# Grouped attention: the queries of heads 4 to 7 biased in one VectorE pass and split on POOL

**Profiler page.** The page is one execution under the profiler, slowest core; times in us unless marked ns, Lnnn a source line. Parts: engine busy times, 40 slices in busy tenths (PEclk is TensorE's granted clock), DMA queues, the critical chain, the costliest instruction groups (busy, mean ns, idle before and its releaser), DMA issues.

```text
span 171.3 us, 3541 instructions; the slowest of 8 cores (167.7 to 171.3 us)
## 1 busy us (share of the span) xinstructions
PE 150.1 (88%) x1212; PEld 137.4 (80%) x1212; DVE 110.4 (64%) x308; ACT 107.1 (63%) x294; POOL 76.6 (45%) x78
## 2 busy tenths in 40 slices
PE   0398989999999999999889999999879798899970
PEld 0278989999999988999779998999659596587640
DVE  0246879779779776656877688677250169778442
ACT  2126694696696686263676867765276449999710
POOL 0054093562652858936096569200049896000001
PEclk9999999999999999999999999999999888678885
DMA  4999968999684599505995124694000000000000
GB/s 125 255 280 329 266 234 264 290 312 332 222 289 122 204 279 239 190 0 129 261 336 170 65 85 101 119 275 161 0 0 4 0 2 0 0 6 0 0 4 31
DMA packets 8657, 25.60 MB, mean 149 GB/s; under 512 B 1088, under 2 KB 1344, under 8 KB 8384
## 3 DMA queue, kind: packets, MB, share of 16 engines
q1 hardware_dynamic: 8496, 25.11, 49.1%
q10 hardware_dynamic: 144, 0.28, 0.9%
HBM read 25.25 MB, written 0.13 MB: 148 GB/s over the span
## 4 chain that ended last, share of the span: by engine, by line
PE 55%; ACT 15%; DMA 12%; DVE 9%; issue 4%; POOL 3%; POOLq 0%; SPq 0%; ACTq 0%; DVEq 0%
ACT wqo_ring L630 5%; PE Ob L985 5%; PE Qb L951 4%; DMA wqo_ring<-wo_dram 4%; DMA wkv_ring<-wkv_dram 4%; DMA first<-first_dram 4%; DVE prob L679 3%; PE PTb L974 3%; PE Kb L893 3%; PE Kb L895 3%; PE Kb L894 3%; PE Vb L893 3%; PE Vb L895 2%; PE Vb L894 2%; POOL wkvl L360 2%
## 5 line engine op out<-in xcount | busy, mean ns | idle before, releaser
L360 POOL TENSOR_TENSOR wkvl<-wkv_ring,wkvh 128x1024 fp32r<-128x1024 f32 (+1 forms) x15 | 34.5, 2301 | 40.2 <-ACT wkvh L500 32.8
L538 ACT ACTIVATE prob<-Sb,nmax 128x257 f32<-128x257 f32 x32 | 14.9, 472 | 12.2 <-DVE nmax L671 12.1
L484 ACT ACTIVATE keys_hi<-Kb 128x512 fp32r<-128x512 f32 x16 | 9.6, 599 | 17.7 <-PE Kb L895 14.5
L679 DVE TENSOR_SCALAR prob<-prob,rsum 128x256 f32<-128x256 f32 x32 | 19.7, 656 | 0.6
L893 PE MATMUL Kb<-cTh,wkvl 128*128 128x256 f32 x60 | 17.5, 292 | 1.0 <-POOL wkvl L360 0.9
L985 PE MATMUL Ob<-PT,values 128*128 128x128 f32 x128 | 17.3, 278 | 0.8 <-ACT PT L546 0.8
L893 PE MATMUL Vb<-wkvh,cTl 128*128 128x256 f32 x60 | 17.9, 299 | 0.0
L951 PE MATMUL Qb<-hT,wqo_ring 128*128 128x128 f32 x128 | 16.9, 275 | 0.6 <-ACT hT L551 0.6
L378 POOL TENSOR_TENSOR rstd<-rstd,minus_half 128x1 f32<-128x1 f32 x4 | 3.0, 748 | 31.1 <-DVE rstd L716 31.1
L894 PE MATMUL Kb<-cTl,wkvh 128*128 128x256 f32 x60 | 16.9, 281 | 0.0
L895 PE MATMUL Kb<-cTh,wkvh 128*128 128x256 f32 x60 | 16.9, 281 | 0.0
(11 more groups left out here) (154 smaller groups left out, 430.6 us busy)
## 6 DMA issues: line engine op xcount, KB each, us to landing
wkv_ring<-wkv_dram SPq DMA_DIRECT2D x13, 768.0 KB, 6.7
wqo_ring<-wq_dram SPq DMA_DIRECT2D x16, 256.0 KB, 6.8
wqo_ring<-wo_dram SPq DMA_DIRECT2D x16, 256.0 KB, 6.0
wkv_ring<-w_dram SPq DMA_DIRECT2D x2, 1024.0 KB, 9.8
wkv_ring<-wkv_dram SPq DMA_DIRECT2D x4, 256.0 KB, 7.5
wkv_ring<-wkv_dram SPq DMA_DIRECT2D x2, 512.0 KB, 10.0
rows<-rows_dram SPq DMA_DIRECT2D x1, 832.0 KB, 8.6
gw<-gw_dram SPq DMA_DIRECT2D x1, 640.0 KB, 7.5
```

Of the source, the lines that this page charges most:

```text
L360: pool.tensor_tensor(wkvl[i][:, part], wkv[J % RAW_KV][:, part], wkvh[i][:, part].bitcast(F32), ALU.subtract).then_inc(wkv_lo, 1)
L538: act.activation(prob[:, h, :], Sb[h][:, 0:T1], ACT.Exp, bias=nmax[:, h:h + 1], accum_out=sums[:, h:h + 1]).then_inc(exp_done, 1)
L679: ins = dve.tensor_scalar(prob[:, h, 0:S], prob[:, h, 0:S], rsum[:, h:h + 1], None, ALU.mult)
```

**Old kernel.**

| what | value |
|---|---|
| median of 3 runs | 172.85 us (172.61 to 174.04) |
| the profiled execution | 173.11 us |
| its slowest core (4): span | 171.3 us |
| spans of the 8 cores | 167.7 to 171.3 us |
| busy, share of the span: TensorE / VectorE / ScalarE / POOL | 88% / 64% / 63% / 45% |

**Computes.**

```python
# x (B=4, l=256, 256) from the layers before; ctx_2048 (4, 256, 256)
q = x @ Wq + bq                     # 32 heads of 8: 8 key heads, 4 query heads on each
k = ctx @ Wk + bk                   # 8 key heads of 8
v = ctx @ Wv + bv
scores = einsum('bkgld,bksd->bkgls', q, k) / sqrt(8) + mask
attn = softmax(scores)
out = einsum('bkgls,bksd->bkgld', attn, v)
x = out @ Wo + bo + x
return layer_norm(x) * gamma + beta
```

**Change tried.** The evictions and subtractions of heads 4 to 7 are gone. VectorE adds the bias to all four heads in one pass from `Ob` into a free part of `values`; POOL makes the rounded copy and the remainder from there. TensorE waits for these before the scores of head 4, and for VectorE's pass alone before it overwrites `Ob`.

```diff
+        q_rest = values_flat[:, 0:4 * Q].rearrange("p (k q) -> p k q", k=4)
...
             for k in range(4, KVH):
                 key_blocks(k)
+
+            pool.wait_ge(rest_sum, 1)
+            pool.tensor_copy(QT[:, 4:KVH, :], q_rest).then_inc(rest_hi, 1)
+            pool.wait_ge(rest_hi, 1)
+            lower = slice(P // 2, P)
+            pool.tensor_tensor(QT[lower, 4:KVH, :], q_rest[lower], QT[lower, 4:KVH, :].bitcast(F32),
+                               ALU.subtract).then_inc(rest_lo, 1)
...
                 if k < KVH:
                     grouped_exps(k)
-                if k == 0:
-                    for j in range(4, KVH):
-                        grouped_query_hi(j)
...
             mask_and_max(1)
+            dve.wait_ge(gq_done, query_place(KVH - 1)[2])
+            dve.tensor_tensor(q_rest, Ob[:, :].rearrange("p (k q) -> p k q", k=4),
+                              over_columns(cols[:, C_GQ + 4:C_GQ + KVH], 4, Q), ALU.add).then_inc(rest_sum, 1)
             for k in range(KVH):
                 if k + 2 < KVH:
                     mask_and_max(k + 2)
-                if k == 0:
-                    for j in range(4, KVH):
-                        grouped_query_lo(j)
...
                 pe.wait_ge(kp_ready, k + 1)
-                pe.wait_ge(gq_lo, k + 1)
+                if k < 4:
+                    pe.wait_ge(gq_lo, k + 1)
+                else:
+                    pe.wait_ge(rest_lo, 1)
...
                 if k == 1:
 
-                    pe.wait_ge(gq_lo, KVH)
+                    pe.wait_ge(rest_sum, 1)
                     pe.wait_ge(vz_ready, TC * NA)
```

More of the change, by code:

```diff
@@ L216, in build @@
         gq_done, gq_hi, gq_lo = sem("gq_done"), sem("gq_hi"), sem("gq_lo")
+        rest_sum, rest_hi, rest_lo = sem("rest_sum"), sem("rest_hi"), sem("rest_lo")
         g_scored, g_masked, g_exp, g_turned = sem("g_scored"), sem("g_masked"), sem("g_exp"), sem("g_turned")
```

**Predicted.** The prediction took ScalarE to set the pace in the grouped attention. From 172.85 us it took off 1.14 us of evictions and gave back 0.2 us in TensorE's waits: 171.9 us, range 171.1 to 172.9.

**Effect.** New time over old: 0.9943, so faster.

| what | before | after |
|---|---|---|
| median of 14 executions | 172.81 us | 171.95 us |
| ratio (95% interval) | | 0.9943 (0.9923 to 0.9963) |
| the profiled execution | 173.11 us | 172.24 us |
| span of its slowest core | 171.3 us (core 4) | 170.5 us (core 1) |
| grouped stage, cores at full TensorE clock | 31.04 to 31.07 us | 30.03 to 30.11 us |

The ratio is worth 0.98 us (172.81 x 0.0057), with the interval from 0.64 to 1.33 us.

What follows compares the result with a forecast made beforehand.

Steps and rivals of the forecast that it cites:

- ScalarE sets the pace and the evictions are on its path: Grouped attention: ScalarE has hardly a gap up to the last head, so removing four evictions at 142.71 saves 1.14 us.
- Giving back 0.2 us in TensorE's waits: Grouped attention: 0.2 us of the saving lost to waits of TensorE, which also stands in the chain between 146.4 and 150.8.
- VectorE's one pass takes 0.69 us and the masks behind it come in time: Ahead of head 2's masks: a 0.69 us copy as measure; masks end near 145.1, first half near 144.4, ScalarE wanting about 145.2.
- VectorE is no part of the gain: VectorE at 144.48: 1.17 us of work removed, but the forecast sum subtracted only ScalarE's 1.14 us.
- POOL's pair: Rounding copy and subtraction on POOL, free at 144.15: 0.8 us estimated for rounding 512 columns, 1.41 us for a 128x512 subtraction.
- The slack at TensorE: Ahead of head 4's scores: low parts ready near 146.5, TensorE wanting them near 147.6, about 1 us of slack.
- The danger named: POOL's pair above about 4.5 us holds head 4's scores, then transposes ScalarE needs, ending slower; at 4.9 us, 173.3 us.

**Why the prediction was right.**

The main cause is settled: the four ScalarE evictions, 1.02 us, stood in the middle of a list that sets the pace of the grouped stage (from TensorE's transpose of x into `Qb` to the last VectorE pass), and taking them off shortens the stage by the same amount, 31.05 to 30.03 us on cores at full TensorE clock. With ScalarE evictions of the same kind put back into the changed kernel the stage is 31.04 or 31.05 us again; with only these evictions taken out of the kernel before it is 30.04 us. The total moved by 0.98 us (0.64 to 1.33), the step that this predicts: 171.95 us against 171.9 us forecast.

Point by point:

- ScalarE sets the pace and the evictions are on its path: right. The term was 1.14 us, from the slowest core in the profile (core 4), where ScalarE had to wait for TensorE's projection just ahead of them and all of their time counted. At full clock they are as long (1.12 us from the first start to the last end), but start while the instruction ahead is still ending, and take 1.02 us of the chain. The Trainium skill, in "ScalarE: Activation LUTs", section "What ACT_TABLE_LOAD costs", gives about 387 ns for such an instruction and an overlap of 93 ns back to back: an estimate from it is 1.18 us for the four. The trace has 0.37 us for one alone, but 1.02 us of the chain for the four, and that is what the stage lost.
- Giving back 0.2 us in TensorE's waits: wrong, nothing was given back. The step that failed was to read TensorE's place in the chain as a feature of the kernel. It was one of a stretch at low clock on that core: its transposes, value sums and scores stood in the chain from 146.43 to 150.75, and its granted clock (the share of full speed that TensorE gets) was 0.50 for most of that time. On core 1, at full clock, the chain of the same kernel has ScalarE alone from 140.11 to 160.84, and on core 5, at an even 0.81, from 142.29 to 160.57. The two errors, 0.12 us too much removed and 0.2 us too much given back, nearly cancelled; that the forecast came within 0.05 us is in part luck.
- VectorE's one pass takes 0.69 us and the masks behind it come in time: right, 0.69 us measured, and ScalarE's exponentials of head 2 start with no wait. That VectorE is no part of the gain is also right: without its relief, with the ScalarE evictions alone left out, the stage at full clock is as short (30.04 us). But it has little room behind head 2's masks. Its 1.17 us of subtractions put back there, on top of the pass, lengthened the stage by 0.44 us at full clock, and by 1.3 to 1.6 us on the cores whose clock fell.
- POOL's pair: I had 0.8 and at most 1.41 us, measured 0.61 and 1.28 us. The slack at TensorE was given as 1 us; it is 0.5 us (low parts ready at 147.63, wanted at 148.14). The low parts of the queries, which POOL makes, were not late (10.16 us behind the transpose into `Qb`, forecast 10.6 us); TensorE wanted them earlier than forecast, since that time was read from the core with the low clock. Counted the same way, head 4's scores started at 12.8 us on core 4 before the change (148.73 less 135.92), but at 11.6 us on core 1 (147.86 less 136.30). The danger named, that a long pair holds head 4's scores and through them ScalarE, is a real path but a soft one: with POOL's pair done twice the low parts came 2.02 us later and the stage grew by 0.36 us, since TensorE's transposes end 1.09 us ahead of the eviction that wants them (149.53 and 150.62 in the changed kernel). The forecast had the gain used up when POOL needs 4.5 us. In that run the doubled work took 3.99 us from its first start (145.88) to its last end (149.87), 0.65 us of the gain were left (30.40 against 31.05 us) and ScalarE was waiting for it already. If each further microsecond costs one, the point lies at about 4.6 us; that is an estimate, and no run went there.

A second effect was not in the prediction. TensorE's granted clock falls to 0.50 for some 3 us on some cores of some executions, after its waits near head 1's transposes. It can be counted by the mean clock of a core over an execution. Each profiled core with a mean under 0.9885 had such a stretch, and no core above it did, save two kinds: core 5 in the kernel before (0.957) had an even 0.81 instead, and core 4 (0.947) had both. Cores with a mean near 0.95 are therefore left out of the count; there are none or two in each count. So counted the clock fell on 97 of 232 cores in the kernel before, and on none of 102 in the changed one. Another 22 of the 232 have a mean of 0.989 or 0.990, which is not clearly on either side.

In the kernel before this was nearly free: the core that ended last was one of them in 12 of 29 executions, no more than their share, with a median of 173.85 us against 173.87 us for the other 17, and two profiled cores with it took 31.05 and 31.23 us for the stage against 31.05. So it is not where the 0.98 us came from. With the ScalarE evictions left out but VectorE's subtractions in their old place it fell on 12 of 78 cores and cost 0.65 us of the stage on each of the two that the traces show. The counts for before and after are from two series of runs, so the size of that difference is less sure than its direction. In the series of the 97, the changed kernel with POOL's pair done twice had it on none of 64 cores.

**What to carry to other kernels.**

When one engine's list has no gap through a stage, an instruction taken out of it is worth its full share of the chain (here 1.02 us), and moving it to other engines costs nothing as long as their results arrive in time: with the queries' work moved to VectorE and POOL the stage took 30.03 us, and with ScalarE's evictions simply left out 30.04 us. Before pricing such a step, compare the chain on several cores: a core with a stretch at low TensorE clock shows terms and waits that the others do not have. And be careful with work put just ahead of where another engine feeds TensorE: with 1.17 us of it there, TensorE waited 1.22 us more, and the cores whose clock then fell lost 0.9 to 1.2 us on top.

**What the runs showed of the hardware.**

TensorE's clock fell behind waits of 2.0 us in one piece, and behind waits of 0.98 and 0.61 us. How often it fell differed with the waits near head 1's transposes:

| kernel | TensorE's waits there | cores with a low stretch |
|---|---|---|
| before | 2.00 us | 97 of 232 |
| changed, ScalarE evictions put back | 1.99 us | 32 of 78 |
| changed, VectorE subtractions put back | 0.98 and 1.22 us, 0.6 us of work between | 32 of 78 |
| before, ScalarE evictions left out | 0.98 and 0.61 us, 0.6 us of work between | 12 of 78 |
| changed | 0.98 us | 0 of 102 |
| changed, POOL's pair twice | 0.98 and 1.58 us, about 1.7 us of work between | 0 of 64 |

The waits are from cores at full clock. The counts go by the mean clock of a core, as said above, without the cores with a mean near 0.95. On core 0 of the kernel before the granted clock was 0.50 from 145 to 148 us, the lower of its two levels (1.2 GHz of 2.4), and where the clock had fallen two 512-column matmuls took 1.22 us instead of 0.73. The sentence "the default state is throttled, and activity releases the throttle" stands in the Trainium skill, in "TensorE: Matmul & The Clock Gate", section "What's actually happening". The traces agree with it in part: within this stage the clock fell behind waits, and the kernels with one wait of 2 us, or with two waits close together, had most of the falls. But the sum of the waits does not order them: 0.98 and 1.58 us with 1.7 us of work between had none. Equal waits in the same kernel gave a fall on one core and none on another (0.98 and 1.22 us: granted clock 0.56 on core 2, 1.00 on core 1), and no run shows what decides which core pays.

POOL's subtraction of 64x512 took 1.28 us, one of 128x512 elsewhere in the kernel 1.41 us, and its rounding copy of 128x512 0.61 us. VectorE's two-input pass and its copy of 128x512 took 0.69 us each, both out of PSUM, and the pass with one short operand that is repeated. The Trainium skill, in "GPSIMD Engine Reference", section "4.1 Engine selection", has two-input work on this engine about twice as slow as on VectorE and one-input work about equal. The traces agree with both as far as these pairs compare: 1.41 against 0.69 us, and 0.61 against 0.69 us.
